# One row gather of x with plain transfers, and expert-row gathers split into lower and upper slots

## The edit

x is read by one indirect gather of 64 whole samples (16 KB each) into a staging area; four plain transfers write it to memory in sorted order and four read it back as token tiles. The places at which TensorE transposes the tiles between the Gram-Schmidt steps move from steps 8 to 22 to steps 12 to 21. VectorE sorts the two slots of each token into a lower and an upper one, with their gates. The area of the expert rows is first filled with zeros by ten transfers. SyncE counts the stored blocks; GpSimd waits until the blocks of the experts 0 to 6 are stored and starts the lower gathers of ten tiles, then waits for all blocks and starts the upper ones, each held back by a count of transposed tiles, with the six lower ones left between them. The lists of semaphore names are left out of the diff.

```diff
--- before.py
+++ after.py
@@ -40,6 +40,7 @@
 LEAD = 3
+EARLY = 10
 RING = 4
@@ -106,7 +107,7 @@
         perm = sb("perm", [NS, NS])
-        mapx = sb("mapx", [P, TILES], I32)
+        order = sb("order", [NS, 1], I32)
         seN = sb("seN", [NS, SE])
@@ -144,10 +145,12 @@
         sq = xT
+        xs = big[0:NS, 2 * NT:4 * NT]
         hrow = X
...
         hdram = nc.dram_tensor("h_rows", [NT, D], F32).ap()
+        xdram = nc.dram_tensor("x_sorted", [NT, D], F32).ap()
         edram = nc.dram_tensor("expert_rows", [NB1 * P, D], F32).ap()
@@ -203,6 +206,10 @@
         sloti = sb("sloti", [P, TILES, 2], I32)
+        lohf, glh = (sb(n, [P, 2, TILES]) for n in ("lohf", "glh"))
+        lohi = sb("lohi", [P, 2, TILES], I32)
+        isl, term = sb("isl", [P, 2, TILES]), sb("term", [P, 2, 2, TILES])
+        cb6 = sb("cb6", [1, 1], I32)
         slpi = sb("slpi", [P, TILES, 2], I32)
@@ -289,7 +296,7 @@
         GS_BUSY, LOGIT_BUSY, STYLE_BUSY, GATHER_BUSY, LAST_BUSY = 2, 11, 1, 12, (24, 12)
-        GS_XT = (8, 9, 10, 11, 12, 13, 14, 16, 17, 18, 19, 20, 21, 21, 22, 22)
+        GS_XT = (12, 12, 13, 14, 16, 16, 17, 17, 18, 18, 19, 19, 20, 20, 21, 21)
         GS_MLP = (13, 18, 20, 22, 25, 27)
@@ -317,13 +324,16 @@
...
         hg_ready = [sem(f"hg_ready{i}") for i in range(RING)]
         es_stored = [sem(f"es_stored{i}") for i in range(RING)]
+        xs_ready = sem("xs_ready")
+        xs_stored = [sem(f"xs_stored{i}") for i in range(GROUPS)]
         x_ready = [sem(f"x_ready{i}") for i in range(RING)]
-        yg_ready = [sem(f"yg_ready{i}") for i in range(RING)]
+        ylo_ready = [sem(f"ylo_ready{i}") for i in range(RING)]
+        yhi_ready = [sem(f"yhi_ready{i}") for i in range(RING)]
         w1_ready = sem("w1_ready")
@@ -365,8 +375,16 @@
                 sp.dma_start(dst, src).then_inc(ld_rows, 16)
-            for r in range(RING):
-                sp.wait_ge(x_ready[r], 16 * (TILES // RING))
+            sp.wait_ge(xs_ready, 16)
+            rows = NS // GROUPS
+            for g in range(GROUPS):
+                sp.dma_start(xdram[g * GW:(g + 1) * GW, :].rearrange("(s t) d -> s (t d)", t=T),
+                             xs[g * rows:(g + 1) * rows, :]).then_inc(xs_stored[g], 16)
+            for g in range(GROUPS):
+                sp.wait_ge(xs_stored[g], 16)
+                sp.dma_start(g128(X, g), xdram[g * GW:(g + 1) * GW, :].rearrange("(i p) d -> p i d", p=P)).then_inc(x_ready[g], 16)
+            for g in range(GROUPS):
+                sp.wait_ge(x_ready[g], 16)
             sp.dma_start(w2[:], exp_w2.rearrange("e (c p) d -> p e c d", p=P)).then_inc(ld_w2, 16)
@@ -378,8 +396,12 @@
             sp.wait_ge(oh88_ready, 1)
+            for b in range(0, NB1, RING):
+                n = min(RING, NB1 - b)
+                sp.dma_start(edram[b * P:(b + n) * P, :].rearrange("(r p) d -> p r d", p=P), es[:, 0:n, :]).then_inc(rows_zero, 16)
             for j in range(NB2):
                 norm_rows(j)
+            sp.wait_ge(rows_zero, 16 * ((NB1 + RING - 1) // RING))
@@ -397,6 +419,11 @@
+            def row_done(b):
+
+                sp.wait_ge(es_stored[b % RING], 16 * (b // RING + 1))
+                sp.sem_inc(rows_done, 1)
+
             def first_weights2(b):
@@ -405,6 +432,8 @@
                 store(b, r)
+                if b:
+                    row_done(b - 1)
                 if NB1 - RING <= b < NB1 - 2:
@@ -414,6 +443,7 @@
             blocks(NB1, step1)
+            row_done(NB1 - 1)
             first_weights2(NB1 - 2)
@@ -476,16 +506,10 @@
-            def gather_x(i):
-                if i >= RING:
-                    pool.wait_ge(x_ready[i % RING], 16 * (i // RING))
-                pool.indirect_dma_start(
-                    out=X[:, i, :], out_offset=None, in_=x.rearrange("s t d -> (s t) d"),
-                    in_offset=bass.IndirectOffsetOnAxis(ap=mapx[:, i:i + 1], axis=0)).then_inc(x_ready[i % RING], 16)
-
             pool.wait_ge(mapx_ready, 1)
-            for i in range(RING):
-                gather_x(i)
+            pool.indirect_dma_start(
+                out=xs, out_offset=None, in_=x.rearrange("s t d -> s (t d)"),
+                in_offset=bass.IndirectOffsetOnAxis(ap=order[:, 0:1], axis=0)).then_inc(xs_ready, 16)
             const(pool.memset(tri[:], 1.0))
@@ -497,8 +521,6 @@
             pool.tensor_scalar(sid[:], idf[:], pidx[0:SUBJ, :], None, ALU.is_equal).then_inc(sid_ready, 1)
-            for i in range(RING, TILES):
-                gather_x(i)
             const(pool.memset(onesrow[:], 1.0))
@@ -591,16 +613,13 @@
-            for r in range(RING):
-                pool.wait_ge(es_stored[r], 16 * len(range(r, NB1, RING)))
-
-            def gather_y(i):
+            def gather_y(i, k):
+                done = (ylo_ready, yhi_ready)[k][i % RING]
                 if i >= RING:
-                    pool.wait_ge(yg_ready[i % RING], 32 * (i // RING))
-                for k in range(2):
-                    pool.indirect_dma_start(
-                        out=yg[:, i, k, :], out_offset=None, in_=edram,
-                        in_offset=bass.IndirectOffsetOnAxis(ap=sloti[:, i, k:k + 1], axis=0)).then_inc(yg_ready[i % RING], 16)
+                    pool.wait_ge(done, 16 * (i // RING))
+                pool.indirect_dma_start(
+                    out=yg[:, i, k, :], out_offset=None, in_=edram,
+                    in_offset=bass.IndirectOffsetOnAxis(ap=lohi[:, k, i:i + 1], axis=0)).then_inc(done, 16)
@@ -610,8 +629,20 @@
+            pool.wait_ge(lohi_ready, 1)
+            lower = pool.value_load(cb6[0:1, 0:1], min_val=1, max_val=NB1)
+            pool.wait_ge(rows_done, lower)
+            pool.sem_inc(lower_done, 1)
+            pool.wait_ge(lower_done, 1)
+            for i in range(EARLY):
+                gather_y(i, 0)
+            pool.wait_ge(rows_done, NB1)
             for i in range(TILES):
-                gather_y(i)
+                if i >= RING:
+                    pool.wait_ge(xT2_ps, i - RING + 1)
+                gather_y(i, 1)
+                if i % 2 == 1 and EARLY + i // 2 < TILES:
+                    gather_y(EARLY + i // 2, 0)
                 if i >= 7 and i % 2 == 1:
@@ -663,8 +694,10 @@
                     act.activation(seN[:], ps[5][0:NS, 3 * P:3 * P + SE], ACT.Copy).then_inc(side_sb, 1)
-                elif i == 17:
+                elif i == 18:
                     columns_of_x(1)
+                elif i == 20:
+                    columns_of_x(2)
                 elif i == 19:
@@ -673,12 +706,11 @@
                 elif i == 22:
-                    columns_of_x(2)
+                    act.wait_ge(pooled_ps, 1)
+                    act.activation(pooledT[:], ps[3][:, 0:NS], ACT.Copy).then_inc(pooled_sb, 1)
                 elif i == 23:
...
                     act.activation(hyp2T[:], ps[5][:, 0:NS], ACT.Identity, bias=col[:, c_hb2:c_hb2 + 1]).then_inc(side_sb, 1)
-                    act.wait_ge(pooled_ps, 1)
-                    act.activation(pooledT[:], ps[3][:, 0:NS], ACT.Copy).then_inc(pooled_sb, 1)
                     columns_of_x(3)
@@ -826,7 +858,7 @@
                 g = t // GT
-                pe.wait_ge(x_ready[t % RING], 16 * (t // RING + 1))
+                pe.wait_ge(x_ready[g], 16)
                 m = pe.transpose(ps[RESP_BANK[g]][:, t % GT * P:(t % GT + 1) * P], X[:, t, :], ident[:])
@@ -880,10 +912,7 @@
             pe.wait_ge(perm_ready, 1)
-            for q in range(SPT):
-                last = mm(ps[3][q * T:(q + 1) * T, P:P + TILES], tokv[:], perm[:].rearrange("s (i q) -> s q i", q=SPT)[:, q, :],
-                          start=True, stop=True)
-            last.then_inc(mapx_ps, 1)
+            mm(ps[3][0:NS, P:P + 1], perm[:], pidx[0:NS, :], start=True, stop=True).then_inc(mapx_ps, 1)
             pe.wait_ge(consts, N_MEAN)
@@ -1177,6 +1206,7 @@
             dve.memset(half[VO:P, VO:P], 1.0)
+            dve.memset(es[:], 0.0)
             dve.memset(gram[:], 0.0).then_inc(gs_zero, 1)
@@ -1192,7 +1222,7 @@
                     dve.wait_ge(mapx_ps, 1)
-                    dve.tensor_scalar(mapx[:], ps[3][:, P:P + TILES], pmod[:], None, ALU.add).then_inc(mapx_ready, 1)
+                    dve.tensor_copy(order[:], ps[3][0:NS, P:P + 1]).then_inc(mapx_ready, 1)
                 if 0 < k < PK - 1 or k == PK - 1:
@@ -1373,6 +1403,18 @@
             dve.tensor_copy(trig2[:].rearrange("p b k -> p (b k)"), ps[3][:, 2 * P:2 * P + 8 * NB2])
+            f0, f1 = slotf[:, :, 0], slotf[:, :, 1]
+            dve.tensor_copy(cb6[:], cb[0:1, E - 2:E - 1])
+            dve.tensor_tensor(lohf[:, 0, :], f0, f1, ALU.min)
+            dve.tensor_tensor(lohf[:, 1, :], f0, f1, ALU.max)
+            dve.tensor_tensor(isl[:, 0, :], f0, f1, ALU.is_lt)
+            link(dve.tensor_tensor(isl[:, 1, :], f1, f0, ALU.is_lt))
+            for k in range(2):
+                dve.tensor_tensor(term[:, k, 0, :], gates[:, :, 0], isl[:, k, :], ALU.mult)
```

(15 more changed lines are left out.)

## The program it belongs to

```
U_o, V_o = gram_schmidt(U), gram_schmidt(V); basis = U_o @ V_o.T         # 32 columns each
x = x + strength[:, None, None] * ((x @ basis) @ basis.T[:, :32] @ resp_w.T + resp_b + safety_bias)
h = norm_over_tokens(layernorm(x)) * gamma(subject) + beta(subject)
gates, idx = top_k(softmax(h @ router_w), 2)                             # per token
x = x + sum of gates[k] * expert(idx[k])(h)                              # relu, 128 -> 512 -> 128
x = layernorm(gelu(x @ Wi[e] + bi[e]) @ Wo[e] + bo[e] + x) * gamma[e] + beta[e]   # e per sample
out = rotate pairs of x by theta and phi
```

## Where the time went without the edit

| what | us |
|---|---|
| median of three runs | 308.24 |
| lowest and highest | 307.41, 309.27 |
| the profiled execution, its own time | 310.41 |
| its span in the profile | 308.7 |
| PE busy | 223.3 (72%) |
| VectorE (DVE) busy | 174.7 (57%) |
| GpSimd (POOL) busy | 131.4 (43%) |
| ScalarE (ACT) busy | 128.6 (42%) |

### Its profile

The page is one execution under the profiler, slowest core; times in us unless marked ns, Lnnn a source line. Parts: engine busy times, 40 slices in busy tenths (PEclk is TensorE's granted clock), DMA queues, the critical chain, the costliest instruction groups (busy, mean ns, idle before and its releaser), DMA issues.

```text
span 308.7 us, 6376 instructions
## 1 busy us (share of the span) xinstructions
PE 223.3 (72%) x1442; PEld 184.7 (60%) x1442; DVE 174.7 (57%) x677; ACT 128.6 (42%) x390; POOL 131.4 (43%) x202
## 2 busy tenths in 40 slices
PE   2775499874596528999999999973588777799300
PEld 1143374372264424899999999732587666699300
DVE  4864675578987972365555555311044476567920
ACT  2322253536604060476666666300265254467100
POOL 4577734004240376545555551077436742010270
PEclk9999999995575558999999999998559879899955
DMA  1211399633343101245567444332234433342010
GB/s 21 43 41 52 87 320 336 164 66 84 85 80 105 46 23 33 58 96 116 111 102 110 100 112 87 127 110 52 76 110 108 122 103 99 85 119 54 16 47 0
DMA packets 34023, 28.62 MB, mean 93 GB/s; under 512 B 7122, under 2 KB 26620, under 8 KB 33988
## 3 DMA queue, kind: packets, MB, share of 16 engines
q1 hardware_dynamic: 28420, 17.53, 23.3%
q0 software_dynamic: 2976, 5.97, 8.6%
q10 hardware_dynamic: 2592, 4.72, 5.3%
HBM read 23.54 MB, written 5.05 MB: 93 GB/s over the span
## 4 chain that ended last, share of the span: by engine, by line
PE 51%; DVE 18%; issue 10%; POOL 10%; DMA 3%; ACT 2%; another core or an unknown queue 2%; POOLq 0%; ACTq 0%; SPq 0%; DVEq 0%
PE bank L1011 18%; PE bank L1031 12%; PE bank L1078 7%; POOL big L482 4%; PE bank L912 3%; POOL ohp L569 2%; POOL big L601 2%; PE bank L1007 1%; DVE x1r L1261 1%; PE bank L1075 1%; DVE bst L1266 1%; PE bank L874 1%; PE bank L961 1%; DVE big L1454 1%
## 5 line engine op out<-in xcount | busy, mean ns | idle before, releaser
L588 POOL DMA_INDIRECT hg<-h_rows,map x39 | 37.1, 950 | 36.1 <-PE bank L1007 30.4
L1031 PE MATMUL bank<-w,hid 128*128 x312 | 41.6, 276 | 0.4 <-issue 0.4
L1011 PE MATMUL bank<-hgT,ws 128*128 128x128 f32 x312 | 41.3, 275 | 0.7 <-issue 0.7
L601 POOL DMA_INDIRECT big<-expert_rows,sloti x32 | 30.8, 962 | 22.5 <-DMA expert_rows<-es 13.5
L1031 PEld LDWEIGHTS bank<-w,hid 128*128 128x128 f32 x312 | 38.0, 192 | 1.1 <-issue 1.0
L1011 PEld LDWEIGHTS bank<-hgT,ws 128*128 128x128 f32 x312 | 37.9, 192 | 0.9 <-issue 0.9
L750 ACT ACTIVATE hid<-bank,bh 128x128 f32<-128x128 f32 x78 | 24.4, 364 | 32.4 <-PE bank L1011 19.6
L799 ACT ACTIVATE hid<-bank,bh 128x128 f32<-128x128 f32 x88 | 25.2, 372 | 28.0 <-PE bank L1011 16.6
L1390 DVE TENSOR_SCALAR hid<-bank,bh 128x128 f32<-128x128 f32 x78 | 23.7, 345 | 21.7 <-PE bank L1011 17.4
L1078 PE MATMUL bank<-wo,hid 128*128 x176 | 28.5, 315 | 8.1 <-issue 5.7
L1078 PEld LDWEIGHTS bank<-wo,hid 128*128 128x128 f32 x176 | 26.3, 229 | 8.9 <-issue 8.8
(11 more groups left out here) (323 smaller groups left out, 384.5 us busy)
## 6 DMA issues: line engine op xcount, KB each, us to landing
ws<-in_L_cond_Wi_dram ACTq DMA_DIRECT2D x18, 256.0 KB
b2blk<-in_L_cond_exp_b_dram SPq DMA_DIRECT2D x39, 64.0 KB
expert_rows<-es SPq DMA_DIRECT2D x39, 64.0 KB
w<-in_L_cond_exp_w_dram SPq DMA_DIRECT2D x1, 2048.0 KB, 15.6
gb<-in_L_cond_gamma_dram SPq DMA_DIRECT2D x22, 64.0 KB, 2.9
gb<-in_L_cond_beta_dram SPq DMA_DIRECT2D x22, 64.0 KB, 3.1
h_rows<-big SPq DMA_DIRECT2D x4, 256.0 KB, 2.2
ws<-in_L_cond_Wi_dram SPq DMA_DIRECT2D x4, 256.0 KB
```

The costliest lines, as they stand in the source:

```text
L588: pool.indirect_dma_start(out=hg[:, b % RING, :], out_offset=None, in_=hdram, in_offset=bass.IndirectOffsetOnAxis(ap=map1[:, b:b + 1], axi ...
L601: pool.indirect_dma_start(out=yg[:, i, k, :], out_offset=None, in_=edram, in_offset=bass.IndirectOffsetOnAxis(ap=sloti[:, i, k:k + 1], axi ...
L1011: last = mm(ps[2 + 2 * (c // 2) + u][:, c % 2 * P:(c % 2 + 1) * P], ws[:, w, c * P:(c + 1) * P], rows, start=True, stop=True)
L1031: last = mm(ps[6 + u][:, 0:D], hid[:, u, c, :], w2[:, bass.ds(e, 1), c, :], start=(c == 0), stop=(c == FC - 1))
```

## Measured

Run time went up by 2.1%.

The changed kernel takes 315.84 us (median of 10 runs, 312.66 to 318.00) against 309.16 us for the kernel before (10 runs on the same chip). The ratio is 1.021, interval 1.016 to 1.026: slower by about 2%; the interval is clear of no change, but does not lie wholly above 2%. The profiled execution took 313.99 us, its span is 312.3 us against 308.7 before, so the trace is of one of its quicker executions. The reader should keep in mind that the two spans differ by only 3.6 us where the medians differ by 6.7.

The account below looks back on a forecast made before the run. The prediction took the Gram-Schmidt start and the handover from token to sample experts to act on the end: 308.2 - 2.5 (handover) - 4 (gelu wait) - 2 (start) = about 300 us, 291 to 309 in 8 of 10 cases.

Parts of the forecast that it names:

- the extra waits of SyncE: SyncE's added waits for its count of stored blocks: counted as hidden, no time booked.
- ten early gathers were free because they fit into idle time: Handover to sample experts: ten gathers, 12.5 us, fit into GpSimd's 13.55 us of idle time; 2.5 us gain counted.
- The rival named against the forecast: Handover: block count reached at 195 us, not 187.4, upper gathers queue behind early ones, 313 us; slower overall 0.15.
- The wait of 8 us before the first gelu: ScalarE's 8.01 us after the first combine: removal worth about 10 us with the clock, over one in three, 4 booked.
- late instruction fetch: Supposed reason for ScalarE's 8.01 us wait before the first gelu, whose input was there while gathers ran.
- The start: Gram-Schmidt start: one gather of x replaces 16 and VectorE's 4.28 us stall; TensorE may wait 1 to 3; net gain 2 us.
- the first group of x: At the start: x goes out and back at 2.2 us per 256 KB each way, first group at about 24 us.

## Looking back

### Why the prediction was wrong

The prediction was 300 us, faster; the kernel came out slower by 2%, at 315.8 us.

**The main cause of the slower time is SyncE's count of landed stores**, which the prediction had put away as hidden ("the extra waits of SyncE"). This is the step that failed. In the changed kernel without this count (GpSimd waits for the stores directly) the time was 307.5 us and not 315.8; in the kernel before with the count alone it was 319.7 us and not 308.5. SyncE waits after each store for the store before it to land, and the same queue issues the next store and the bias rows for the block four ahead. In the chain that ended last such a landing took 3.1 to 4.1 us; two blocks, the time that a store had to land without holding anybody up, take 3.8 us at 1.89 us each, less SyncE's own steps. So the queue fell behind, and VectorE's queue stood for 44.1 us at its wait for bias rows and free buffers, against 1.8 us before. The blocks then took 2.14 us each and not 1.86. The Trainium skill, "DMA: Bandwidth & Descriptors", Anatomy of one DMA, puts most of a transfer's fixed 2 us on the wait for the write receipt, for transfers that GpSimd issues; the stores here are issued by SyncE, and the traces show that their landing is long (3.1 to 4.1 us for 64 KB), but not its parts. The count also let the early gathers go late, at 204.9 us, so that their burst fell on SyncE's last steps: the last two stores, whose rows were added at 208.5 and 210.6 us, went out at 216.9 and 217.6, behind steps of SyncE that wait for nothing and yet come only every 0.70 us.

**The second step that failed: ten early gathers were free because they fit into idle time.** They fit, but they were not free. While indirect gathers run back to back, 1.25 us apart, the other engines take up what TensorE releases late. Ten extra gathers in the idle time of the kernel before, with unused data, made it 14.1 us slower and moved the last expert rows from 198.2 to 210.2 us; ten plain transfers of the same bytes left that at 198.2, and the time at a ratio of 1.004 (0.998 to 1.009). What the early start gave, the token experts lost: with the count out of the way, the last expert rows still came at 210.3 us (199.8 us in the kernel with only the new way of x), and the kernel was no faster than before (0.997, interval 0.994 to 1.001). So the forecast of 300 us was missed by 7.5 us even without the count. With the early gathers six in number and spaced by blocks the last rows came at 201.1 us, and the kernel was faster than before by 1.4% (interval 0.9 to 1.9%), at 305.9 us. Where the burst fell in the changed kernel itself, at 204.9 to 217.1 us, its own cost was not separated from that of the count.

**The rival named against the forecast was nearer than the forecast.** It said that the count would let the gathers go late, at 195 us, and that the upper ones would queue behind them, for 313 us. In the trace the gate opened at 204.9, and the upper gathers started 18.3 us later than before. But the rival gave no reason for the lateness and left the token experts as they were. Which block is counted was not the reason: the lower gathers need 33 of 39 blocks, and in the kernel before the 33rd was added at 187.75 us and on its way to memory 0.3 us later. The lateness came from the count's own slow queue, so that the rival came near the time partly by luck.

**The wait of 8 us before the first gelu went away, and what lies behind the first combined tile was under-sized.** The changed kernel needed 89.5 us from there to the end and not 103.6: 14.1 us less, where the prediction gave the whole effect 10 us and booked 4. Of these, 5.0 us lie before the first gelu (7.1 us after the first combined tile and not 12.1) and 9.1 us behind it. TensorE's clock may have a part in the latter: it stood at the lower level (0.50) from 214 to 230 us in the kernel before, under the first sample blocks, and in the changed kernel from 222 to 228 us, ahead of them. The reason given for the wait was wrong: it was not a late instruction fetch. In the run with ten early gathers and no count, ScalarE and VectorE were released in the same instant, 203.60 us, 7.6 us after TensorE's products, and no instruction transfer lay between 192 and 211 us. The wait stands beside bursts: in the kernel with spaced early gathers twelve gathers run in a row from 203.73 us on and ScalarE still waits for 8.6 us, and in the changed kernel, where seven run in a row from 219.23, it does not. Yet that kernel with its wait also needed only 94.5 us behind the first tile. So most of the gain there is not this wait. The four kernels with the split and the pacing need 80.6 to 84.4 us behind the first gelu and the five without them 86.3 to 91.5; neither was tried alone, and the cause of the gain stays open.

**The start was over-sized: 2 us of gain, measured none.** The prediction had the first group of x at 24 us. It came at 28.4, because its stores stood in SyncE's queue behind the small loads until 19.2 us and took 5.3 us to land. With the new way of x alone the kernel took 308.9 us against 308.5 (ratio 1.002, interval 0.998 to 1.006). TensorE idled 6.2 us for x where the stalls of VectorE (4.3 and 1.5 us) had been; that the one paid for the other is a reading of the traces, and no run separates them. The granted clock of 0.50 from 20 to 60 us in the changed kernel, against 1.00 in the trace of before, is no part of it: the kernel before with the count alone, which reads x as before, shows 0.50 there too, and adds its first expert rows at 128.2 us against 127.6.

### What to carry to other kernels

A wait for landed data must not stand in a queue that later transfers need: put it in the engine that wants to know, or in a queue with nothing behind it, and compare the landing time with the time that the loop leaves it (here two blocks). Idle time of GpSimd is not free for indirect gathers while TensorE hands over to other engines every microsecond or two; a few dummy gathers in that idle time show the price before anything is built on it. Fewer early gathers, spaced by the progress of the other engines, kept the last expert rows at 201.1 us here, against 210.3 with ten in a row, but the kernel gained only 1.4% on the one before. When a change moves the same work to another place, look for waits that move with it: here the waits beside bursts of gathers (8.0 us on ScalarE and 10.7 us on VectorE) had been in the profile before, under releasers that it could not name.

### What the runs showed of the hardware

Gathers of 128 rows of 512 bytes issued at 1.25 us go with late starts, by up to 10.3 us, of work of ScalarE, VectorE and GpSimd that waits on TensorE, at both ends of the kernel; at one gather per 1.89 us, through the token experts of the kernel before, there is one such wait, of 1.1 us. The lateness grows within a burst: with ten early gathers and no count the down products of one block were taken up 3.6 us late, the up products of the next 7.6 us late, the down products of that one 10.3 us late, and 2 us after the last gather the signals were prompt again. What VectorE released to TensorE was taken up within 0.06 us in the same burst. Ten plain transfers of the same bytes brought no such lateness.

SyncE and ScalarE can be slowed too. In the last 7 us of the changed kernel's early gathers their register steps come only singly or in pairs every 0.70 us; a load of weights that SyncE issues in 0.7 us elsewhere took 2.8 us there.

Whether TensorE's signals or the true ends of its matmuls are late, and through what the gathers act on them, stays open; no run here tells. One rival was not tested: the recording of the trace. In the bursts the trace loses most of its own semaphore records: with ten extra gathers it holds 6 of the 15 increments that the engines' instructions make between 188 and 200 us, with ten plain transfers 42 of 43 between 187 and 199 us. Every execution here was recorded (each has a span and a clock of its own), so none tells whether the gathers would cost as much where nothing is recorded.
